# Edge counts replaced by a search in the sorted edges; the sort begun in the first stage and continued among the experts

### Which function is being tuned?

```python
probs = softmax(x @ gate_w + gate_b); idx = argmax(probs)            # layer 0, routing
pos = (cumsum(one_hot) * one_hot).sum(-1) - 1; kept = pos < C
hmid = relu(einsum('ecd,edf->ecf', buf, w1) + b1); ybuf = einsum('ecf,efd->ecd', hmid, w2) + b2
...
e = leaky_relu(a_src[src] + a_dst[dst], 0.2)                          # layer 1, edges and self loops
ee = exp(e - segment_max(e, dst)[dst]); denom = segment_sum(ee, dst)
agg = segment_sum(h[src] * (ee / denom[dst]), dst) + b_gat
scores = layernorm(agg).mean over heads; top 2 of 4; w = softmax
out = sum over experts of g * (gelu(x @ W1 + b1) @ W2 + b2)
```

### Which lines change?

All edge counting goes (EdgeCount, its loads, one-hots, matmuls and `node_ranges`). The sort's network becomes one list, NETWORK. Its first 79 steps (levels 1 to 12, without turns) run in stage 1, ten per image in the place of the one-hots on VectorE, whose loop over the images is written out. The key loads move to ScalarE's queue, ahead of the clearing of xb. Several small tiles and the norm's scratch share one buffer. In stage 2, now written out without loops, 107 steps follow by a plan of 7.0 us per slab; the 12 turns among them use PSUM bank 7, with one group of four transposes before the up products, one after each of the four, and three inside down. A turn sits two slabs behind the step before it, and no step is due in between. The last 26 steps (23 rows, one sign, two turns) run in stage 3 ahead of its slot 0, at `SORT_US` = 12.0.

Then, in slots 1 to 5, one key in 64 (a sample of 64 columns) is counted by one-hots; the running sums tell for each node the block of 64 sorted edges in which its range begins. POOL gathers these blocks, 32 indirect DMAs for each of 8 groups of nodes, two buffers, and VectorE counts in them the destinations that are smaller (`block_rank`, in slots 10, 16, 19, 25, 28, 34, 37, 43). In slot 44 TensorE shifts the starts to ends by two matmuls. All scatters into v follow that; the values for them stay in a tile for all images.

```diff
+def sort_network():
+
+    steps = []
+    for k in range(1, LF + LP + 1):
+        if k >= LF:
+            steps.append(("sign", k, 0))
+        if k > LF:
+            steps.append(("turn", 0, 0))
+            steps += [("rows", k, j - LF) for j in range(k - 1, LF - 1, -1)]
+            steps.append(("turn", 1, 0))
+        steps += [("both" if k < LF else "rows", k, j) for j in range(min(k, LF) - 1, -1, -1)]
+    return steps
...
+NETWORK = sort_network()
+COST = {"sign": 2.4, "rows": 4.6, "both": 5.0, "turn": 0.1}
+SORTED_A = sum(k <= LF for _, k, _ in NETWORK) - sum(kind == "turn" for kind, _, _ in NETWORK)
+NTURN = 8
...
+def compare_step(nc, keys, sign, z):
+
+    kind, k, j = NETWORK[z]
+    x, y = keys[z % 2], keys[1 - z % 2]
+    if kind == "sign":
+        m = k - LF
+        if m == 0:
+            return nc.vector.tensor_scalar(y[:], x[:], sign[:, 0:1], None, ALU.mult)
+        return nc.vector.tensor_scalar(y[:], x[:], sign[:, m - 1:m], sign[:, m:m + 1], ALU.mult, ALU.mult)
+    if kind == "rows":
+        vx, vy = (a[:].rearrange("p (m two d) -> p m two d", two=2, d=1 << j) for a in (x, y))
+        nc.vector.tensor_tensor(vy[:, :, 0], vx[:, :, 0], vx[:, :, 1], ALU.min)
+        return nc.vector.tensor_tensor(vy[:, :, 1], vx[:, :, 0], vx[:, :, 1], ALU.max)
+    exchange_half(nc, x, y, k, j, 0)
+    return exchange_half(nc, x, y, k, j, 1)
...
-                hist.load(sp, i)
...
-                    if events[0] > LAG:
-                        hist.count(pe, i, events[0] - LAG - 1)
...
+            for key, from_ in zip(keys, (edges[1], edges[0])):
+                act.dma_start(key[:].bitcast(I32), from_).then_inc(keys_loaded, 16)
...
-            with dve.Fori(0, B) as i:
-                hist.begin(dve, i)
+            dve.wait_ge(part_made, 1)
...
+            key, low = (z[:].bitcast(I32) for z in keys)
+            for i in range(B):
...
-                for k in range(len(order)):
-                    hist.make(dve, i, k)
-                hist.end(dve, i)
+                if i == 0:
+                    dve.wait_ge(part_made, 3 + LP)
+                    dve.wait_ge(keys_loaded, 32)
+                    nc.vector.tensor_scalar(key, key, 256.0, None, ALU.add).then_inc(key_step, 1)
+                    dve.wait_ge(key_step, 1)
+                    nc.vector.tensor_scalar(key, key, 15, None, ALU.logical_shift_left).then_inc(key_step, 1)
+                    dve.wait_ge(key_step, 2)
+                    nc.vector.tensor_tensor(key, key, low, ALU.bitwise_or).then_inc(key_step, 1)
+                for z in range(starts[i], starts[i + 1]):
+                    dve.wait_ge(key_step, 3 + z)
+                    compare_step(nc, keys, sign, z).then_inc(key_step, 1)
...
+        SLAB_US = 7.0
+        slab_of, turn_at = {}, {}
+        n, left, z = 0, 2 * SLAB_US, SORTED_A
+        while n < SLABS - 1 and z < len(NETWORK):
+            kind = NETWORK[z][0]
+            if kind == "turn" and n + 4 > SLABS:
+                break
+            slab_of[z] = n
+            left -= COST[kind]
+            if kind == "turn":
+                turn_at[n + 2] = (len(turn_at), z)
+                n, left = n + 2, SLAB_US
+            z += 1
+            while left <= 0:
+                n, left = n + 1, left + SLAB_US
+        begun = z
+        assert NETWORK[begun - 1][0] != "turn"
...
+            def key_turn(n, q):
+                if n not in turn_at:
+                    return
+                t, z = turn_at[n]
+                if q == 0:
+                    pe.wait_ge(turn_in, t + 1)
+                if NTURN * t + q:
+                    pe.wait_ge(turn_act, NTURN * t + q)
+                for k in range(4):
+                    mm = nc.tensor.transpose(bank[7][:, k * P:(k + 1) * P], turn_source(keys, z, 4 * q + k), ident[:])
+                mm.then_inc(turn_psum, 1)
...
+            for n in range(SLABS + 1):
+                if n + 1 < SLABS:
+                    turn(n + 1)
+                key_turn(n, 0)
...
+            def key_copy(n, q):
+                if n not in turn_at:
+                    return
+                t, z = turn_at[n]
+                act.wait_ge(turn_psum, NTURN * t + q + 1)
+                nc.scalar.copy(turn_target(keys, z, q), bank[7][:].rearrange("p (b q) -> p b q", b=4)
...
+            for n in range(SLABS):
+                for z in range(SORTED_A, begun):
+                    if slab_of[z] == n:
+                        sort_step(z)
+                s = n // STEPS % 2
+                if n % STEPS == 0:
+                    dve.wait_ge(wload[s], 64 * (n // STEPS // 2 + 1))
+                dve.wait_ge(down_psum, n + 1)
+                if n >= 2:
+                    dve.wait_ge(y_stored[n % 2], 16 * (n // 2))
+                nc.vector.tensor_tensor(y[:, n % 2], bank[5 + n % 2][:].rearrange("p (k d) -> p k d", d=P),
+                                        b2[:, s].unsqueeze(1).broadcast_to([P, 4, P]), ALU.add).then_inc(y_ready, 1)
...
-SORT_US = 9.5
...
+SORT_US = 12.0
...
+RANKED = (10, 16, 19, 25, 28, 34, 37, 43)
...
+            def search(k):
+                j, q = divmod(k, 4)
+                if q == 0 and j >= 2:
+                    pool.wait_ge(ranked, 3 * (j - 1))
+                for t in range(q * QT, (q + 1) * QT):
+                    n = j * TILES + t
+                    nc.gpsimd.indirect_dma_start(near_i[:, j % 2, t], None, blocks,
+                                                 bass.IndirectOffsetOnAxis(ap=last_i[:, n:n + 1], axis=0)
+                                                 ).then_inc(rank_got[j % 2], 16)
...
+            pool.wait_ge(keys_stored, 48)
...
+            gather(2)
+            pool.wait_ge(idx_ready, 1)
+            for k in range(4 * B):
+                search(k)
+                if k % 7 == 6:
+                    gather(3 + k // 7)
+            gather(7)
+            pool.wait_ge(ranges_ready, 1)
             for i in range(B):
-                if i + 2 < B:
...
+                if 0 <= g - sort_end - 3 < PORTIONS:
+                    for c in range(PART * (g - sort_end - 3), PART * (g - sort_end - 2)):
+                        if c % 2 == 0:
+                            pe.wait_ge(hot_ready, c // 2 + 1)
+                        h = hots[:, c // 2 % 8, :, c % 2]
+                        nc.tensor.matmul(pvt[:, 0:NHI], h[:, 0:P], h[:, P:], start=(c == 0),
+                                         stop=(c == BLOCK - 1)).then_inc(counted, 1)
...
+                if g == RANGES:
+                    pe.wait_ge(dev_t, (RANGES - 12) // LT + 1)
+                    pe.wait_ge(ranked, 3 * B)
+                    nc.tensor.matmul(pvt[:, 0:NTL], upward, frst[:, 0:NTL], start=True, stop=False)
+                    nc.tensor.matmul(pvt[:, 0:NTL], around, frst[:, 1:NTL + 1], start=False,
...
+            def block_rank(j):
+                dve.wait_ge(rank_got[j % 2], 16 * TILES * (j // 2 + 1))
+                c = slice(j * TILES, (j + 1) * TILES)
+                nc.vector.tensor_tensor(near[:, j % 2], near_i[:, j % 2],
+                                        node[:, c].unsqueeze(2).broadcast_to([P, TILES, BLOCK]),
+                                        ALU.is_lt).then_inc(ranked, 1)
+                dve.wait_ge(ranked, 3 * j + 1)
+                nc.vector.tensor_reduce(cum[:, c], near[:, j % 2], AX.X, ALU.add).then_inc(ranked, 1)
+                dve.wait_ge(ranked, 3 * j + 2)
+                nc.vector.tensor_tensor(frst[:, c], cum[:, c], tot[:, c], ALU.add).then_inc(ranked, 1)
...
+                if 0 <= g - sort_end - 2 < PORTIONS:
+                    first = PART * (g - sort_end - 2)
+                    dve.wait_ge(done, 3)
...
+                if g in RANKED:
+                    if g == RANKED[0]:
+                        dve.wait_ge(rank_made, 8)
+                    block_rank(RANKED.index(g))
...
-            experts_sems = experts(nc, passed, xb, yb, v, (w["src"], w["dst"], counts), keys, ident, w["experts"])
-            node_ranges(nc, counts, (last_i, first_i, has), endtab, ident)
-            combine_conv_sort(nc, x1, yb, x3, hn, rows, adst, v, first_i, (slots, gates0), ln, ident, w["conv"],
-                              (srcs, dsts, cont), keys)
```

670 lines of the change are left out of this document (287 added, 383 removed).

### What does the profiler show before the change?

The page is one execution under the profiler, slowest core; times in us unless marked ns, Lnnn a source line. Parts: engine busy times, 40 slices in busy tenths (PEclk is TensorE's granted clock), DMA queues, the critical chain, the costliest instruction groups (busy, mean ns, idle before and its releaser), DMA issues. The chain is left out here.

```text
span 9113.6 us, 118133 instructions
## 1 busy us (share of the span) xinstructions
PE 7979.5 (88%) x40287; PEld 5854.7 (64%) x40287; DVE 6386.4 (70%) x11720; ACT 2166.9 (24%) x4101; POOL 4938.5 (54%) x4504
## 2 busy tenths in 40 slices
PE   7888888869995699995799999999999999999667
PEld 5666666647774244442577777777777777777467
DVE  6666666658888877776576776777677777676577
ACT  4444444433331122221111111111111111111100
POOL 3333333330002436636777777777777777777484
PEclk9989888879997899997899999999999999999889
DMA  2000000012111122323512121212111111212246
GB/s 112 20 30 30 28 27 27 26 60 93 59 58 52 31 53 64 60 46 60 74 39 47 38 48 38 48 38 48 38 40 46 40 46 39 47 39 47 67 170 245
DMA packets 396668, 504.97 MB, mean 55 GB/s; under 512 B 237141, under 2 KB 311822, under 8 KB 373906
## 3 DMA queue, kind: packets, MB, share of 16 engines
q1 hardware_dynamic: 225522, 260.49, 10.5%
q0 software_dynamic: 140256, 80.42, 6.5%
q10 hardware_dynamic: 30528, 159.40, 4.4%
HBM read 239.89 MB, written 263.86 MB: 55 GB/s over the span
## 5 line engine op out<-in xcount | busy, mean ns | idle before, releaser
L1807 POOL DMA_INDIRECT e_row<-rows_dram,e_idx x3328 | 3160.5, 950 | 1024.4 <-issue 1012.8
L1702 PE MATMUL e_found<-e_pieces,e_hot 128*128 128x512 f32 x12288 | 3043.7, 400 | 0.0
L1702 PEld LDWEIGHTS e_found<-e_pieces,e_hot 128*128 128x128 f32 x12288 | 2245.3, 188 | 498.7
L1839 DVE TENSOR_TENSOR e_hot<-e_spread,e_lows 128x1024 fp32r<-128x1024 f32 x770 | 935.6, 1215 | 316.1 <-PE e_spread L1688 316.1
L1864 DVE TENSOR_TENSOR e_prod<-e_found,e_pick 128x512 f32<-128x512 f32 x768 | 530.2, 690 | 799.7 <-PE e_found L1702 794.3
L1869 DVE TENSOR_REDUCE e_row<-e_prod 128x16 f32<-128x512 f32 x768 | 785.3, 1023 | 0.0
L1772 ACT ACTIVATE e_ex<-e_dx 128x512 f32<-128x512 f32 x64 | 38.5, 602 | 2935.8 <-DVEq L1900 2935.8
L383 POOL COPY a_xc<-a_xp 128x1573 f32<-128x1573 f32 x104 | 390.4, 3758 | 607.3 <-PE a_bank L437 558.1
L1715 PE MATMUL e_bank<-e_h,e_w 128*128 128x512 f32 x1024 | 534.8, 648 | 175.7 <-ACT e_hid L1762 175.7
L392 POOL DMA_INDIRECT xb_dram<-a_so,a_sidx x256 | 250.9, 980 | 743.7 <-DVE a_sidx L673 579.7
L1106 POOL DMA_INDIRECT c_yt<-yb_dram,keep_slots x256 | 396.2, 1548 | 447.7 <-DVE c_yg L1326 368.3
(11 more groups left out here) (379 smaller groups left out, 12692.6 us busy)
## 6 DMA issues: line engine op xcount, KB each, us to landing
ys_dram<-e_y ACTq DMA_DIRECT2D x64, 1024.0 KB, 3.9
f_ye<-ys_dram SPq DMA_DIRECT2D x64, 1024.0 KB, 5.4
e_row<-rows_dram,e_idx POOLq DMA_INDIRECT x3328
res_dram<-e_st ACTq DMA_DIRECT2D x64, 768.0 KB, 5.5
xb_dram<-a_taps ACTq DMA_DIRECT2D x4, 5120.0 KB
b_tok<-xb_dram SPq DMA_DIRECT2D x80, 256.0 KB, 2.6
yb_dram<-b_y ACTq DMA_DIRECT2D x80, 256.0 KB, 2.0
x_dram<-a_xs SPq DMA_DIRECT2D x9, 2048.0 KB, 6.2
```

Source lines behind the costliest of these rows:

```text
L1702: mm = nc.tensor.matmul(found[k % 2][:].rearrange("p s c -> p (s c)"), hot[:, k % 2, g], pieces[:, q, g].rearrange("p s c -> p (s c)"), st ...
L1807: nc.gpsimd.indirect_dma_start(row[:, s, u], None, rows, bass.IndirectOffsetOnAxis(ap=idx[:, s, u:u + 1], axis=0)).then_inc(gath[s], 16)
L1839: nc.vector.tensor_tensor(hot[:, k % 2], spread[:].unsqueeze(1).broadcast_to([P, HG, P]), lows[:].unsqueeze(2).broadcast_to([P, HG, P]), A ...
```

### What were the times without the change?

| | us |
|---|---|
| median of 3 executions | 9093.94 (9077.78 to 9103.13) |
| the profiled execution | 9115.42, span 9113.6 |
| stage 1 / stage 2 / ranges / stage 3 | 2030 / 820 / 12 / 1478 |
| edge states, joining, output | 4774 |

### What was predicted before the run?

TensorE was taken to set the patch phase, stage 2 and stage 3's steady part, with ScalarE next in the patch phase. Stages 1 to 3 gave -218 - 169 - 140 = -527, from median 9093.9 to 8567 us; range 8450 to 8790.

### Faster or slower?

Run time went down by 6.1%.

The changed kernel takes 8545.65 us (median of four runs, 8535.02 to 8546.72), the kernel before 9098.53 (four runs, 9077.78 to 9110.16): a ratio of 0.939, 95% interval 0.9372 to 0.9407. The forecast was 8567 in a range of 8450 to 8790. The profiled execution has a span of 8543.5 us, 570 less than the 9113.6 of before. The direction and the size are right; how the 570 came together is not what was forecast, as the stages show.

A forecast was written before the change was run, and what follows sets the result against it.

The forecast's parts named there:

- the patch phase: Stage 1, first transpose to last count per image: falls from 102.7 to 78 us, gain 24.7 x 8 = 198.
- I take it that a copy gets in there: Stage 1: POOL's copy enters at a sort step's end, waiting 0 to 4.66 us, 5.0 on average with signalling and copying.
- rival A: Stage 1: POOL's copy waits for one VectorE instruction only; phase 70, 64 us less, total 8503; chance 0.17.
- 6.5 us for the nine rows that meet the sort: Stage 1: nine patch rows beside the sort take 6.5 us each, four take 5.0, making the phase 78 us.
- The warning at the prediction's end: Stage 1: prediction is wrong if TensorE's patch-phase clock, 0.95 at 92% busy, falls with its load.
- The drains: Stage 2: old loop drains at three turn ends, 19.7 us between outputs instead of 9.9; written out, 29 us saved.
- it is level, and a double buffer hides a slab; I allow 10 us: Stage 2's longest runs: VectorE's 57 us of sort and 5.5 of outputs against TensorE's 59.5; costs 10 us.
- Start: Stage 3 before the first convolution: fewer sort steps against turns, key splitting and stores; called even, 0 +/- 15 us.
- B: Stage 1: POOL's copy waits out all ten sort steps; phase 105, 216 us more, total 8783; chance 0.12.
- C: Stage 3: POOL's queue sets the pace, 704 DMAs at 1.76 us; 1465 instead of 1323, total 8709; chance 0.09.
- D: Stage 3: VectorE's rankings and searches block each other; 2613 instead of 1323 us, total 9857, threshold 2.35; chance 0.03.
- E: Stage 2: the sort sets the pace, VectorE idle around turns; 801 instead of about 657 us, total 8711; chance 0.07.

The follow-up runs named there:

- short steps: Changed kernel with each of 66 sort steps of the kind 'both' cut into 16 instructions of 128x256 instead of four of 128x1024: 8559.14 us.
- the late store: Changed kernel with ScalarE issuing each stage 2 output's store one slab later: 8478.61 us, 0.9316 of the kernel before.
- the scatters by quarters: Kernel of 8458.63 us (three earlier edits), with POOL waiting for each quarter of an image's table before that quarter's scatters in stage 3: 8444.96 us.
- the twice-issued searches: Changed kernel with 240 of stage 3's 256 search DMAs issued twice, the second into unused columns: 8759.37 us.

### Why was the prediction right, and where it was not?

**Stage 1, the patch phase (forecast -198, measured -290).** The floor was nearly right: 65.0 us of ScalarE from the earlier trace rows gave 70 with what surrounds it; 65.8 was measured, the same with VectorE empty (65.7), and 70.7 in image 0. Two steps above it failed. The first is "It waited through a whole run of unbroken count instructions ... Sort steps have a real end ... I take it that a copy gets in there": the 8.59 us row was read rightly, but what kept the copy out was, by the count above, the number of short one-hots that had run without a true wait, and four sort instructions of 1024 columns are too few of them. 103 of the 104 copies waited for one instruction at most. That is rival A's mechanism. The rule of the Trainium skill beside it ("SBUF — State Buffer", "Who interferes with whom": the engine that comes second waits for one instruction) agrees with these 103, 1.55 to 3.28 us, and fails for runs of short ones, 31 to 55 us, and for the 7.92 us copy of image 0. The second is the price: "6.5 us for the nine rows that meet the sort" let each late copy delay its row; the second buffer takes it up, and with copies of up to 4.45 us the phase was 66.4 (short steps). Where seven of eleven copies did wait for a step's end, the term of 8 us per phase was 0.6.

A term that looked safe was mis-sized without harm: ten sort steps, "47 us, under the cover of ScalarE's 65". They last from 918.04 to 979.24, 61.2 us, because each of eleven copies holds VectorE for 1.37. The cover has 4 us left.

**The rest of stage 1 (forecast -30 + 10, measured -47 + 10).** The loop head went as costed: between the last cast and the next centring were 4.57 us, now 0.09. Of the other 2.3 us per image, 1.6 are TensorE's own: its 445 matmuls outside the patch phase took 115.84 us at a granted clock of 0.86 before (a mean over its two levels, 1.2 and 2.4 GHz) and 114.26 (449) at 0.89 after. I had left the clock out outside the patch phase. The warning at the prediction's end, that the clock might fall with the load in the patch phase, was wrong the other way: 1.00, after 0.95, with TensorE busy 94% of the time. The key loads cost the 10 us forecast.

**Stage 2 (forecast -169 with the ranges stage, measured -99).** Slabs and ranges came as forecast: -197 for 79 intervals of 2.50, and -12. The drains gave 17 of the 29: the three intervals took 19.7, 19.2 and 18.6 us, 28 over a slab, but the other 76 averaged 9.80, not 9.94. Turns: 4.91 and 7.52 us over a slab of 7.44, +75 for twelve where I had +60; the copies are 0.58 or 1.02 us by their target, not 0.9, and in the second kind the chain through the bank sets the slab. The step that failed is "it is level, and a double buffer hides a slab; I allow 10 us": 53, which is what 715.7 us leave behind 79 slabs of 7.44 and the turns' 75. The buffers are there, but ScalarE's queue orders the store of this output ahead of the next slab's tokens, so the output's buffer never came into play. I had costed VectorE's load and TensorE's and not asked who stands behind the wait on VectorE; the late store gave back 66, 8 of them in the turn slabs.

**Stage 3 (forecast -140, measured -129).** Steady part: -104 forecast (turns -102, counts +8, idle -10), -102 measured. Tail: -36 and -34, but the match is luck: the last 64 scatters on POOL's queue, which the sum hadn't costed there, hold 22 us of it, as the scatters by quarters show. Start: 0 +/- 15 and +7. The terms hold as a sum; I did not measure turns and counts one by one. POOL: "1.3 to 1.35" per DMA beside 1.32 for searches (1.016 + 0.30); the twice-issued searches show that its queue was hidden up to slot 44 with 105 us to spare. The reason given for the start was only part of it: it is not VectorE's sort alone, since eight fewer steps and a turn less made the start 5 us longer with the counts ahead of the first convolution, and 20 us shorter with them behind it, where the steps alone are 37.

**The rivals.** A was the mechanism of stage 1 and gave 8503; with stage 2's mis-sized term the time came out 43 us above it, close to the forecast by the cancelling of two errors: the total was right by luck. B's price, 105 us, is near what runs of short instructions cost (95 to 120). C and D: POOL did not set the stage, only its tail. (D's threshold is 2.31 us per DMA by its own numbers, not 2.35; and the four bounds around the forecast add up to -88 and +118, wider than the 8490 to 8650 given.) E named the right stage but another cause: the wait lies in ScalarE's queue, not in the turns.

### What carries over to other kernels?

Before you trust a double buffer, read each engine's queue in order: a store, issued by an engine that also feeds the next tile, ties the two producers together in every tile, and the waits list shows it as a release by the wrong engine. A wait seen in a trace is a rule only for the instructions that caused it; look at the true waits of what will stand there after the change and at how many instructions run between them, and at how late the waiting engine may be before anyone notices. And check a forecast by stages, not by its sum: here -110 and +70 nearly cancelled.
